# First-layer cross-attention with keys and values folded into the projection weights

**Trace summary.** One profiled execution on the slowest core, in us unless ns is written; L12 is line 12 of the kernel. 1 busy time (PEld: TensorE's weight loads), 2 busy tenths in 40 slices (PEclk: granted clock), 3 DMA queues, 4 the chain that ended last, 5 costly groups with the idle time before them and its releaser, 6 DMA issues.

```text
span 387.1 us, 7240 instructions; the slowest of 8 cores (381.6 to 387.1 us)
## 1 busy us (share of the span) xinstructions
PE 363.6 (94%) x2624; PEld 299.2 (77%) x2624; DVE 289.9 (75%) x625; ACT 235.5 (61%) x519; POOL 224.5 (58%) x326
## 2 busy tenths in 40 slices
PE   4598999999999999999999999899999989899987
PEld 4576777777767678998999999767766657797976
DVE  3976399889999973676847987889888974687462
ACT  1456578676887862388346318258888996513471
POOL 5994920032379993379623669668588950626450
PEclk9899999999999999999999999999999999998888
DMA  7951002104135131013200234200011111030000
GB/s 196 301 169 54 3 0 83 54 2 136 44 122 164 56 108 56 2 54 116 79 0 2 83 115 163 104 2 23 34 54 57 54 57 54 3 110 0 2 0 27
DMA packets 8834, 26.53 MB, mean 69 GB/s; under 512 B 1216, under 2 KB 2528, under 8 KB 8800
## 3 DMA queue, kind: packets, MB, share of 16 engines
q1 hardware_dynamic: 8512, 25.87, 20.9%
q10 hardware_dynamic: 288, 0.21, 0.3%
HBM read 25.82 MB, written 0.26 MB: 67 GB/s over the span
## 4 chain that ended last, share of the span: by engine, by line
PE 77%; DVE 12%; ACT 6%; issue 2%; DMA 2%; POOL 1%; SPq 0%; DVEq 0%; ACTq 0%
PE bank L587 36%; PE bank L706 11%; PE bank L693 11%; PE bank L673 9%; PE bank L960 3%; PE bank L931 2%; PE bank L889 2%; ACT probs L1231 2%; DMA x<-x_dram 2%; ACT probs L1245 1%; DVE h_low L1494 1%; PE bank L947 1%; DVE h_low L1497 1%; PE bank L935 1%; DVE h_t L1488 1%
## 5 line engine op out<-in xcount | busy, mean ns | idle before, releaser
L1231 ACT ACTIVATE probs<-bank,neg_max 128x512 f32<-128x512 f32 x96 | 65.7, 699 | 11.4 <-DVE neg_max L1696 11.4
L1696 DVE TENSOR_REDUCE neg_max<-bank 128x1 f32<-128x512 f32 x96 | 61.1, 679 | 9.3 <-PE bank L673 9.2
L1238 ACT ACTIVATE probs_t_or_rot<-bank 128x512 f32<-128x512 f32 x72 | 41.8, 606 | 27.0 <-PE bank L693 27.0
L693 PEld LDWEIGHTS bank<-ident,probs 128*128 128x128 f32 x384 | 42.1, 140 | 15.7 <-issue 7.3
L693 PE MATMUL bank<-ident,probs 128*128 128x128 f32 x384 | 52.5, 278 | 1.2 <-ACT probs_t_or_rot L1238 0.7
L706 PE MATMUL bank<-probs_t_or_rot,v_or_q 128*64 128x256 f32 x384 | 46.7, 385 | 0.2
L437 POOL TENSOR_TENSOR qk_or_ff_low<-stage,qk_or_ff_high 128x256 fp32r<-128x256 f32 x56 | 42.0, 783 | 0.9 <-ACT qk_or_ff_high L1145 0.5
L587 PE MATMUL bank<-h_high,qk_or_ff_high 128*128 128x256 f32 (+1 forms) x150 | 38.4, 338 | 4.3 <-DVE h_high L1492 3.5
L1716 DVE TENSOR_SCALAR probs<-probs,recips 128x512 f32<-128x512 f32 x64 | 39.1, 616 | 1.1
L587 PE MATMUL bank<-h_low,qk_or_ff_high 128*128 128x256 f32 (+1 forms) x150 | 36.2, 324 | 2.4 <-DVE h_low L1497 2.4
L706 PEld LDWEIGHTS bank<-probs_t_or_rot,v_or_q 128*64 128x64 f32 x384 | 25.8, 136 | 15.2 <-issue 4.8
(11 more groups left out here) (154 smaller groups left out, 889.7 us busy)
## 6 DMA issues: line engine op xcount, KB each, us to landing
stage<-w_out_dram SPq DMA_DIRECT2D x12, 512.0 KB, 3.8
stage<-w_qk_dram SPq DMA_DIRECT2D x7, 512.0 KB, 5.3
stage<-w_ff_dram SPq DMA_DIRECT2D x6, 512.0 KB, 4.0
stage<-ada_w_dram SPq DMA_DIRECT2D x5, 512.0 KB, 3.8
stage<-w_v_dram SPq DMA_DIRECT2D x4, 512.0 KB, 5.8
stage<-w_xq_dram SPq DMA_DIRECT2D x4, 512.0 KB, 4.0
stage<-ctx_k_dram SPq DMA_DIRECT2D x4, 384.0 KB, 3.9
stage<-ctx_v_dram SPq DMA_DIRECT2D x4, 384.0 KB, 6.0
```

What stands on the lines that cost most here:

```text
L693: ins = pe.transpose(bank[TURN_BANKS[i % 2]][:, jt * P:jt * P + P], probs[:, i, jt * P:jt * P + P], ident[:, :])
L1231: act.activation(probs[:, i, :], bank[SCORE_BANKS[i]][:, :], ACT.Exp, bias=neg_max[:, n % 8:n % 8 + 1], scale=1.0, accum_out=sums[:, n % 8 ...
L1238: act.activation(probs_t(nq)[:, i % 2, :, it * P:it * P + P], bank[TURN_BANKS[i % 2]][:, :].rearrange("p (j i) -> p j i", j=JT), ACT.Copy) ...
L1696: dve.tensor_reduce(neg_max[:, n % 8:n % 8 + 1], bank[SCORE_BANKS[i]][:, :], AX.X, ALU.max, negate=True).then_inc(z.neg_max, 1)
```

**Old kernel.**

| what | value |
|---|---|
| median of 3 runs | 386.69 us (386.19 to 386.76) |
| profiled execution, its own time | 389.15 us |
| its span on the slowest core | 387.1 us (cores 381.6 to 387.1) |
| PE / DVE / ACT / POOL busy, share of span | 94% / 75% / 61% / 58% |
| chain that ended last | PE 77%, DVE 12%, ACT 6%, issue 2%, DMA 2%, POOL 1% |

**Task.**

```python
h = _ada_ln(x, t, n2_w, n2_b)
q = (h @ Wq)            # 256 -> 16 heads x 64
k = ctx @ Wk            # 64 context tokens, 192 -> 16 x 64
v = ctx @ Wv
sim = einsum('bihd,bjhd->bhij', q, k) * scale
attn = softmax(sim)     # over the 64 context tokens of each head
out = einsum('bhij,bjhd->bihd', attn, v)
x = out @ Wo + bo + x
```

**Patch.** The key projection's result is multiplied into the query weights for every head pair (`fold_a`, four float32 steps, during the self-attention), so that scores come from the normed activations by one rounded-format product per unit (`folded_score`). The values are multiplied into the output weights (`fold_b`, four steps, at the head of the stage), so that the transposed probabilities go into the output product directly (`folded_out`). Queries, the float32 scores and the weighing disappear. A unit is now 128 tokens by four pairs. Both folded weights are read out of PSUM in a high part (ScalarE) and a low part (VectorE); GpSimd no longer splits the four weight chunks concerned. The context's values are projected in the turned layout.

```diff
+    def add_folded(name, done):
+        for c in range(2):
+            add_chunk(f"{name}_{c}", a[f"w_{name}"][c, :, :], read=(done, 2 * (c + 1)))
...
-    add_xq(0, (sig[0].v_proj, 2 * TT))
+    add_folded("xq0", sig[1].a_proj)
     add_ff0(0, (sig[0].q_proj, 6))
     add_ff0(1, (sig[0].q_proj, 8))
-    add_out(1, (out_done, outs_before(1, 0)), rounds="act")
+    add_folded("out1", sig[1].b_proj)
...
-        do_split("xq0_0", "xq0_1", "ff0_0", "ff0_1")
...
-        units = 2 * HP // 2
-        for g in range(units):
+        do_split("ff0_2")
+        for g in range(HP):
             cross_normalise(pool, "pool", 1, g)
-            do_split(*{0: ["out1_0"], 1: ["out1_1"], 2: ["ff0_2"], 3: ["ff0_3"], 4: ["v1_0"]}.get(g, []))
...
+                    fold_a(1, 1)
+                else:
+                    pe.wait_ge(sig[1].a, 4)
+                    ctx_turn()
...
-            if s == 6:
...
-            if s in (2, 3):
-                ctx_keys(0, s - 2, PROJ_BANK)
-            if s in (4, 5):
-                ctx_values(0, s - 4, PROJ_BANK)
+            for c in range(2):
+                if s == 2:
+                    ctx_keys(0, c, PROJ_BANK, c)
+                if s == 3:
+                    ctx_turned_values(c, PROJ_BANK)
+            if s in (4, 5, 6):
+                fold_a(*divmod(s - 4, KT))
...
-            if s in (2, 3):
-                pe.wait_ge(sig[1].ctx_k, 2 * (s - 1))
-            if s in (4, 5):
-                pe.wait_ge(sig[1].ctx_v, s - 3)
-            if s == 6:
-                pe.wait_ge(ctx_ready, 2)
...
+            if s == 2:
+                pe.wait_ge(sig[1].ctx_k, 4)
+            if s == 3:
+                pe.wait_ge(sig[1].ctx_v, 2)
+            if s in (4, 5, 6):
+                pe.wait_ge(sig[1].a, s - 3)
...
+        def fold_a(c, kt):
...
+            chunk = chunks[f"xq0_{c}"]
+            pe.wait_ge(*chunk.arrived)
+            for i in range(HP // 2):
+                at = i * D + kt * P
+                ins = mm(bank[PROJ_BANK][:, i * P:i * P + P], chunk.raw[:, at:at + P],
+                         k_diag[:, c * HP // 2 + i, :], start=True, stop=True)
+            ins.then_inc(sig[1].a_proj, 1)
+        def fold_b(f):
...
+            chunk = chunks[f"out1_{f // 2}"]
+            pe.wait_ge(*chunk.arrived)
+            if f >= 2:
+                pe.wait_ge(sig[1].b, f - 1)
+            for i in range(2):
+                at = (2 * (f % 2) + i) * D
+                ins = mm(bank[(O_BANK, PROJ_BANK)[f % 2]][:, i * D:i * D + D], v_diag[:, 2 * f + i, :],
+                         chunk.raw[:, at:at + D], start=True, stop=True)
+            ins.then_inc(sig[1].b_proj, 1)
+        def by_pair(chunk, layer, to, side):
             pe.wait_ge(*chunk.arrived)
             w = chunk.raw.rearrange("p (t c) -> p t c", t=2)
             for i in range(HP // 2):
+                at = (side * HP // 2 + i) * J
                 for kt in range(2):
-                    ins = mm(bank[to][:, i * J:i * J + J], w[:, kt, i * P:i * P + P],
+                    ins = mm(bank[to][:, at:at + J], w[:, kt, i * P:i * P + P],
                              ctx_t[:, layer, kt, :], start=(kt == 0), stop=(kt == 1))
-            ins.then_inc(sig[3 * layer + 1].ctx_k_proj, 1)
+            return ins
+        def ctx_keys(layer, c, to, side=0):
+            by_pair(chunks[f"ctx_k{layer}_{c}"], layer, to, side)\
+                .then_inc(sig[3 * layer + 1].ctx_k_proj, 1)
+        def ctx_turned_values(c, to):
+            by_pair(chunks[f"ctx_v0_{c}"], 0, to, c).then_inc(sig[1].ctx_v_proj, 1)
...
+        def folded_score(g):
...
+            z, (t, c) = sig[1], divmod(g, 2)
+            if g >= 4:
+                pe.wait_ge(z.shifted, g - 3)
+            elif g >= 2:
+                pe.wait_ge(z.b, g + 1)
+            at = c * CHUNK
+            w = [[p[:, at + kt * (CHUNK // 2):at + (kt + 1) * (CHUNK // 2)] for p in v_or_xq_w]
+                 for kt in range(KT)]
+            mm_parts(bank[cross_score_bank(1, g)][:, :], w,
+                     [[y[:, kt, t * P:t * P + P] for y in h] for kt in range(KT)],
+                     h_low(norm_of(1, t // HT)), True).then_inc(z.scores, 1)
...
+        def folded_out(t):
+            inner_ready(1, 2 * t + 1)
+            if t >= HT:
+                pe.wait_ge(sig[1].shifted, 3 + t)
+            out_begin(1, t, HP // 2, (sig[1].inner, 2 * t + 1))
+            inner_ready(1, 2 * t + 2)
+            out_end(1, t, HP // 2, (sig[1].inner, 2 * t + 2))
...
-        units = 2 * HP // 2
+        fold_b(0)
+        fold_b(1)
         h_ready(2)
-        front_q(1, 0)
-        front_q(1, 1)
-        pe.wait_ge(sig[1].ctx_k, 4)
-        pe.wait_ge(sig[1].ctx_v, 2)
-        for g in range(units):
-            cross_score(1, g)
-            if g == 0:
-                norm_turn(3)
-            if g == units - 1:
-                cross_weigh(1, g - 3)
-            if 2 <= g < units - 1:
-                cross_turn(1, g - 2)
-            if g + 2 < units:
-                if g == 2:
-                    h_ready(3)
-                next_q(g + 2)
-                if g >= 2:
-                    cross_weigh(1, g - 2)
-        out_tile(1, 0, units // 2)
-        cross_turn(1, units - 3)
-        out_tile(1, 1, units // 2)
-        cross_turn(1, units - 2)
-        cross_weigh(1, units - 3)
-        cross_turn(1, units - 1)
-        for g in range(units - 2, units):
-            cross_weigh(1, g)
+        pe.wait_ge(sig[1].a, 4)
+        folded_score(0)
+        fold_b(2)
+        folded_score(1)
+        fold_b(3)
+        norm_turn(3)
+        folded_score(2)
+        folded_score(3)
+        cross_turn(1, 0)
+        h_ready(3)
+        folded_score(4)
+        cross_turn(1, 1)
+        folded_score(5)
+        cross_turn(1, 2)
+        folded_out(0)
+        folded_score(6)
+        cross_turn(1, 3)
+        folded_score(7)
+        cross_turn(1, 4)
+        folded_out(1)
+        cross_turn(1, 5)
         norm_turn(4)
-        out_half(1, 1, units)
+        folded_out(2)
+        cross_turn(1, 6)
+        cross_turn(1, 7)
+        folded_out(3)
...
+        def a_high(n):
+            act.wait_ge(sig[1].a_proj, n + 1)
+            act.activation(v_or_xq_w[0][:, n * (CHUNK // 2):(n + 1) * (CHUNK // 2)],
+                           bank[PROJ_BANK][:, :], ACT.Copy).then_inc(sig[1].a_high, 1)
+        def b_high(f):
+            act.wait_ge(sig[1].b_proj, f + 1)
+            act.activation(out_w[0][:, f * 2 * D:(f + 1) * 2 * D], bank[(O_BANK, PROJ_BANK)[f % 2]][:, :],
+                           ACT.Copy).then_inc(sig[1].b_high, 1)
+        def folded_turned_high(g):
+            t, c = divmod(g, 2)
+            act.wait_ge(sig[1].probs_turned, g + 1)
+            act.activation(inner[0][:, c * HP // 2:(c + 1) * HP // 2, t * P:t * P + P],
+                           bank[CROSS_TURN_BANKS[g % 2]][:, :].rearrange("p (s i) -> p s i", i=P),
+                           ACT.Copy).then_inc(sig[1].turned_high, 1)
...
-        for g in range(units):
-            if g >= 2:
-                cross_turned_out(1, g - 2)
-            if g == 1:
-                cross_q_out(g + 2)
+        for g in range(2, HP):
             cross_exp(1, g)
-            if g != 1 and g + 2 < units:
-                cross_q_out(g + 2)
-            if 2 <= g < units - 1:
-                cross_o_high(1, g - 2)
-            do_round(*{0: ["out1_0"], 1: ["out1_1"], 2: ["ff0_2"], 3: ["ff0_3"], 4: ["v1_0"]}.get(g, []))
-        cross_turned_out(1, units - 2)
-        cross_o_high(1, units - 3)
-        cross_turned_out(1, units - 1)
-        for g in range(units - 2, units):
-            cross_o_high(1, g)
+            folded_turned_high(g - 2)
+            if g == 2:
+                do_round("ff0_3")
...
+        def a_low(n):
+            dve.wait_ge(sig[1].a_high, n + 1)
+            at = slice(n * (CHUNK // 2), (n + 1) * (CHUNK // 2))
+            dve.tensor_tensor(v_or_xq_w[1][:, at], bank[PROJ_BANK][:, :], v_or_xq_w[0][:, at],
+                              ALU.subtract).then_inc(sig[1].a, 1)
...
-                    if s in (2, 3):
-                        ctx_k_out(1, s - 2, PROJ_BANK)
+                    if s == 2:
+                        ctx_k_out(1, 0, PROJ_BANK)
...
+                    if s in (4, 5, 6):
+                        a_low(s - 4)
...
+                elif s == HP - 1:
+                    a_low(3)
...
+        def b_low(f):
+            dve.wait_ge(sig[1].b_high, f + 1)
+            at = slice(f * 2 * D, (f + 1) * 2 * D)
+            dve.tensor_tensor(out_w[1][:, at], bank[(O_BANK, PROJ_BANK)[f % 2]][:, :], out_w[0][:, at],
+                              ALU.subtract).then_inc(sig[1].b, 1)
+        def folded_turned_low(g):
+            t, c = divmod(g, 2)
+            p, at = slice(c * HP // 2, (c + 1) * HP // 2), slice(t * P, t * P + P)
+            dve.wait_ge(sig[1].turned_high, g + 1)
+            dve.tensor_tensor(inner[1][:, p, at],
```

(213 more changed lines are left out.)

81 lines of the change are left out of this document (31 added, 50 removed).

**Predicted.** TensorE was taken to bound the kernel where the change acts, with VectorE deciding the changed cross-attention; 5.5 us added less 4.7 gained, plus a little for VectorE's low parts, gave 387.7 us, 8 times in 10 between 383.4 and 391.0.

**Effect.** The edit cost 9.7% of the run time.

The changed kernel takes 424.88 us (median of 4; 422.78 to 425.07) against 386.73 us: a ratio of 1.0975, with a 95% interval of 1.0946 to 1.1003. It is 38 us slower. The forecast was 387.7 us.

The account below looks back on a forecast made before the run.

Parts of the forecast that it names:

- 5.5 us of added TensorE work in the self-attention: Self-attention: wider value projections add 1.9 us and four key folds 3.6, little of it hidden because TensorE has no slack.
- 4.7 us gained in the cross-attention: Cross-attention: TensorE sheds some 11 us, but VectorE then decides, so the feed-forward starts only 4.7 us sooner, near 197.6 us.
- a little more for VectorE's low parts: Self-attention: VectorE's four low parts add a little to the net of 0.8 us; no separate size given.
- four key folds: Self-attention: eight float32 instructions each on TensorE, priced like a score group at 0.9 us, adding 3.6 us.
- eight VectorE units of 2.8 us: Cross-attention: each unit costs VectorE about 2.8 us before and after, for four 512-column passes and the reciprocal.
- four low parts of 0.6: Cross-attention: VectorE makes four new low parts of the folded output weights, 0.6 us each.
- three norm hand-overs: Cross-attention: three hand-overs to norms, about 3 us each, counted towards the feed-forward's start.
- VectorE, which was said to decide: Cross-attention: once TensorE sheds some 11 us, VectorE sets the pace, with the feed-forward starting 4.7 us sooner.
- the prediction's net of 0.8 us: Whole kernel: 5.5 us added less 4.7 us gained makes it 0.8 us slower, before VectorE's low parts.
- The path to the faster side: Last folds fill TensorE's gaps and the norm hand-over skips waiting for VectorE: 7.5 us gained against 4.5 cost, 383.7 us.
- the wider projections: Self-attention: two value projections in the pairwise form, 1.93 us a call instead of about 1.0, adding 1.9 us.

**Why the prediction was wrong.**

The forecast was 387.7 us, a sum of 5.5 us of added TensorE work in the self-attention less 4.7 us gained in the cross-attention. The kernel took 424.9 us, 38 us more than before.

**The main cause: two weight loads came late.** The change multiplies the values' weights at about 88 us and the query weights two units later, during the self-attention. Their loads stand in one in-order queue behind loads whose staging slots are freed only when VectorE has summed norm weights at the end of a unit. TensorE waited 9.6 us for the first (it landed at 98.0 us) and 9.8 us for the second (at 130.3). Changing nothing but the order of the loads, so that these come sooner, brought the ratio to the kernel before from 1.0975 to 1.0306, about 26 of the 38 us. The prediction's step that failed is the one that took the self-attention's cost from TensorE's work alone ("Together 5.5 us, little of it hidden"): it priced the moved work and put the wait for its operands at nothing, without a reason. That stretch grew by 33.2 us instead. The trace before had the answer, with the value load issued at 89.36 us and used at 100.2, and the query load issued at 104.0 and used by TensorE after 159.

**The waits cost more than their length.** Behind them TensorE ran at half clock (0.50 from 98.2 to 109.0 us and from 130.4 to 136.5 us). Against the same groups at full clock that cost 7.9 us. Keeping TensorE busy with idle transpositions in the waits, with the loads as late as ever, gave 4.3 us of the kernel's time back, though TensorE then went on about 3 us later. So 19.4 us of waiting and 7.9 us of slow matmuls account for the 26.7 us by which the stretch shrank with the loads reordered (123.0 to 96.3 us), to within 0.6 us.

**The added TensorE work was sized nearly right.** Without the waits the self-attention stretch took 96.3 us against 89.8, 6.5 us more; 5.5 had been predicted, and a little more for VectorE's low parts. About 0.5 us of the difference is in the four key folds, put at 0.9 us each: three took 1.1 and one 0.9.

**The cross-attention went the other way.** Predicted was 4.7 us sooner; it took 47.9 us instead of 43.2, so 4.7 us longer; that the two numbers are alike is chance. TensorE did shed work there (36.2 us busy against 42.6), and it waited instead. One wait was not in the forecast at all: the split of a feed-forward chunk on GpSimd, placed between the first and the second normalisation, waits for ScalarE, and TensorE then waits 5.4 us for the normalised probabilities. With the loads reordered, moving that split behind all normalisations took the stage from 48.0 to 42.0 us and the kernel 5.5 us down. The stage was then still 3.5 us over the 38.5 us forecast for it, and the term that was mis-sized is its tail. The forecast sum, less eight VectorE units of 2.8 us, four low parts of 0.6 and two of the three norm hand-overs, leaves about 7.5 us from the last reciprocal to the feed-forward; it took 14.2. Before that point the forecast was some 3 us too long: VectorE, which was said to decide, was busy for 25.2 of the stage's first 26.0 us, and TensorE for 24.2. The tail shows in the trace why it is long: the statistics of the next norm stand behind the last two normalisations on GpSimd, TensorE idles 4.2 us until VectorE has applied that norm, and the next output product runs mostly at half clock. No run moved these pieces, so that part is read from the trace and not shown by an experiment.

**What is left of the idea.** With the loads reordered and the split moved the kernel took 394.5 us, a ratio of 1.0173 (1.0155 to 1.0191). The folding itself puts 6.5 us into a stretch where TensorE was full and takes 1.2 us out of one where other engines then hold it up. That agrees with the sign of the prediction's net of 0.8 us, not with its size.

**The path to the faster side** that the prediction named (folds falling into TensorE's gaps, a hand-over without waiting) did not occur: with the loads reordered the stretch with the folds grew by 6.5 us, more than the folds and the wider projections were priced at, and the hand-over behind it took 14.2 us.

**What to carry to other kernels.**

When work moves earlier, look up when its operand is issued and landed in the old trace, and what the queue in front of that load waits for; a load that was issued 10.8 us before its use and took some 7 us to land left 4 us of slack, and the change moved the use 12 us earlier. With slots and one in-order queue, a slow consumer of one chunk delays all chunks behind it, whoever needs them. Repair such a stall by the order of the loads first: moving VectorE's sums, which free the slots, to earlier places in its full list cost the kernel before 6 us by itself. And ask of each engine's list, not only of its total, what stands between two links of the chain.

**What the runs showed of the hardware.**

After a wait of 9.6 us the clock stayed at half for 10.8 us although TensorE was busy for all of it, and after one of 9.8 us for 6.1 us. Behind a wait of 4.2 us in the cross-attention, which ended with another engine's work and not with a load, the clock was low too: with the loads reordered and the split moved, 24 matmuls there took 4.7 instead of 2.9 us. Transpositions of the identity in place of the first two waits kept the granted clock at 1.00.

The stretch from the feed-forward to the end has the same instructions in all these kernels and takes 184.8 us on the slowest core before and 180.8 to 181.2 in the others. That belongs to the one profiled execution of the kernel before, and to one die of it: its cores 2 and 3 take 184.9 and 184.8 us at a mean clock of 0.96, cores 0 and 1 182.3 and 182.1 at 0.99, and the four cores of the other die 180.7 to 181.3 at 1.00. The stretch up to the key projection differs from core to core in every run: 67.4 to 71.1 us before, 65.9 to 72.4 after, 68.1 to 72.3 with both repairs, with medians of 69.3, 69.6 and 69.0. The extremes of the changed kernel had a clock of 1.00 and 0.93 there. What decides which core is slow in it was not tried.
